# dt projection and softplus with heads on partitions, in a two-layer transformer block on eight cores

### Which function is being tuned?

```python
X = conv.reshape(B, L, NHEADS, HEADDIM)              # 8 heads of 64 channels, after conv and silu
dt = jnp.einsum('blhp,hp->blh', X, dt_w) + dt_b      # dt projection
dt = jax.nn.softplus(dt)
A = -jnp.exp(A_log)
decay = jnp.exp(dt[..., None] * A)
drive = dt[..., None] * Bp * X
...
s = d_t * s + b_t                                    # scan over the sequence
...
y = Cp * states + Dp * X
```

### What does the change do?

The dt weights become the stationary operand (each head's column copied four times, 128x32 per channel tile, zero outside the tile's heads), and X moves in float32. The result of channel tile j goes to PSUM partitions 32j to 32j+31, so that the four matmuls take four column tiles of the array, one bank, and each partition group holds its tile's heads; tokens run along the columns. Softplus then works on 128x256 or 128x512 elements, straight from PSUM, in two slices of pj. The spread is one float32 matmul per channel tile with 32 contraction rows (row tile j), issued in pairs into two banks; the bfloat16 parts, their transposes and their eviction go. The bias becomes a per-partition column. The strings ORDER and BANKS are drawn up anew for all engines (not shown).

```diff
     S_COLS += _c
 
 
-C_PARTS = [("sel_q", 2 * P), ("sel_g", HL), ("sel_dt", CT * P), ("sel_cw", RT * P)]
+C_PARTS = [("sel_q", 2 * P), ("sel_g", HL), ("sel_cw", RT * P)]
 C_AT = {}
 C_COLS = 0
 for _n, _c in C_PARTS:
...
     C_COLS += _c
 
 SEL_HALF = C_COLS // 2
+Q = P // CT
+HEAD_COLS = P + NH
 
 
 def selections():
-    c = np.zeros((3 * G, C_COLS), np.float32)
+    c = np.zeros((P, C_COLS + HEAD_COLS), np.float32)
 
     def put(name, k, width, column_of):
         for m in range(width):
...
     for j in range(2):
         put("sel_q", j, P, lambda m: j)
     put("sel_g", 0, HL, lambda m: min(m // R0, E0))
-    for j in range(CT):
-        put("sel_dt", j, P, lambda m: (P * j + m) // (INNER // NH))
     for j in range(RT):
         put("sel_cw", j, P, lambda m: (P * j + m) // F1)
+    for j in range(CT):
+        for m in range(P):
+            c[Q * j + (P * j + m) // (INNER // NH), C_COLS + m] = 1.0
+    for p in range(P):
+        c[p, C_COLS + P + p % NH] = 1.0
     return c
 
 
...
         _halves = range(-(-UNITS[_u] // 2))
         for _k in ([("T", 1, 0), ("T", 1, 1), ("h112", 0), ("route", 0), ("spread", 0), ("hw", 0)]
                    + [("out", h) for h in _halves] + [("T", 2, 0), ("T", 2, 1)] + [("pj", j) for j in range(CT)]
-                   + [("dtp", 0), ("dts", 0)] + [("dt", j) for j in range(CT)]):
+                   + [("dtp", 0)] + [("dt", j) for j in range(CT)]):
             _n += 1
             LIGHT[(_u,) + _k] = _n
         for _norm in range(2):
...
         ident = sb("ident", [P, P])
         identb = sb("identb", [P, P], BF16)
         sel = sb("sel", [3 * G, C_COLS], BF16)
+        heads = sb("heads", [P, HEAD_COLS])
+        dt_wide = sb("dt_wide", [P, CT, Q])
+        dt_bias = sb("dt_bias", [P, 1])
         zero = sb("zero", [P, 1])
         ones = sb("ones", [P, 1])
         eps = sb("eps", [P, 3, TT])
...
         top8 = [sb(f"top8{s}", [P, TT, G]) for s in three]
         idx8 = [sb(f"idx8{s}", [P, TT, G], U32) for s in three]
         mask = [sb(f"mask{s}", [P, 2, TT, G]) for s in three]
-        dt_pre, dt_ln = ([sb(f"{n}{s}", [P, TT, NH]) for s in range(SETS)] for n in ("dt_pre", "dt_ln"))
         prob = [sb(f"prob{s}", [P, TT, G]) for s in three]
         stat = [sb(f"stat{s}", [P, 3, TT]) for s in three]
         sm_stat = [sb(f"sm_stat{s}", [P, 3, TT]) for s in three]
...
         hw_ok, hw_hi, hw_lo = both("hw_ok", 1), both("hw_hi", 1), both("hw_lo", 1)
         pj_in, tap0, conv_ok, X_ok = both("pj_in", CT), both("tap0", CT), both("conv_ok", CT), both("X_ok", CT)
         hist_ok = both("hist_ok", 1)
-        dt_in, dt_log = both("dt_in", 1), both("dt_log", 3)
+        dt_in, dt_log, dt_ok = both("dt_in", 1), both("dt_log", 3), both("dt_ok", 1)
         decay_ok, drive_ok = both("decay_ok", CT), both("drive_ok", CT)
         scan_ok, carry1_ok = both("scan_ok", CT), both("carry1_ok", CT)
         mine_y_ok = both("mine_y_ok", CT)
...
         logits = [Signal(sem, f"logits{s}", 1) for s in three]
         soft_in, soft_exp = ([Signal(sem, f"{n}{s}", 1) for s in three] for n in ("soft_in", "soft_exp"))
 
-        parts_ok, partsT_ok = ([Signal(sem, f"{n}{s}", 1 if s == TS else 2) for s in three]
-                               for n in ("parts_ok", "partsT_ok"))
+        parts_ok, partsT_ok = ([Signal(sem, f"{n}{s}", 1) for s in three] for n in ("parts_ok", "partsT_ok"))
 
         t_full, t_z = sem("t_full"), sem("t_z")
         t_var, t_rstd, t_normed = (Signal(sem, n, 0) for n in ("t_var", "t_rstd", "t_normed"))
...
                 return z_ok[s].sem, LIGHT_Z[u, 1, j]
             signal, n = {"T": (xT_lo, 2 * (i - 1) + j + 1), "h112": (h_in, 1), "route": (logits, 1),
                          "spread": (partsT_ok, 1), "hw": (hw_ok, 1), "pj": (pj_in, j + 1), "dtp": (dt_in, 1),
-                         "dts": (partsT_ok, 2), "dt": (drive_ok, j + 1)}[name]
+                         "dt": (drive_ok, j + 1)}[name]
             return signal[s].sem, signal[s].at(u // SETS, n)
 
         banks.released = released
...
 
         def tail_bank(g, *tile):
             return bank[banks.place[("T", g) + tile]]
+
+        def dt_log_of(s, n):
+
+            return pj[s][:, CT - 2, HIST:HIST + n]
+
+        def dt_of(s, n):
+
+            return pj[s][:, CT - 1, HIST:HIST + n]
 
         def hidden_bank(which, u, i, kind):
             return bank[banks.place["H", which, u, i, kind]]
...
                     sp.dma_start(stage[:, 0:n], wpack[:, a:a + n]).then_inc(piece_in[k], 16)
                     if j == 1:
                         sp.dma_start(sm[:], small).then_inc(consts_in, 16)
+                        sp.dma_start(heads[:], sel_in[:, C_COLS:]).then_inc(consts_in, 16)
                         for half, stage in enumerate(sel_stages):
                             cut = slice(half * SEL_HALF, (half + 1) * SEL_HALF)
-                            sp.dma_start(stage[0:3 * G, 0:SEL_HALF], sel_in[:, cut]).then_inc(consts_in, 16)
+                            sp.dma_start(stage[0:3 * G, 0:SEL_HALF], sel_in[0:3 * G, cut]).then_inc(consts_in, 16)
                     yield
 
             merged(ORDER["SP"], {"A": chain_a(0), "B": chain_a(1), "L": chain_b(0), "R": chain_b(1), "T": chain_t(), "W": chain_w()})
...
                         yield
 
                     dst = claim(("B", u, "dtp", 0, 0))
+                    pe.wait_ge(X_ok[s].sem, X_ok[s].at(c, CT))
                     for j in range(CT):
-                        pe.wait_ge(X_ok[s].sem, X_ok[s].at(c, j + 1))
-                        for t in range(tiles):
-                            mm = pe.matmul(dst[:, t * NH:(t + 1) * NH], X[s][:, j, t * P:(t + 1) * P],
-                                           smc("dt_w", j * NH, NH), start=j == 0 and t == 0, stop=j == CT - 1,
-                                           skip_group_check=True)
-                        if j == CT - 1:
-                            mm.then_inc(full[s].sem, 1)
-                        yield
-                    dst = claim(("B", u, "dts", 0, 0))
-                    pe.wait_ge(parts_ok[s].sem, parts_ok[s].at(c, 2))
-                    spread(dst, parts[s], tiles).then_inc(full[s].sem, 1)
-                    yield
-                    for j in range(CT):
-                        dst = claim(("B", u, "dt", 0, j))
-                        if j == 0:
-                            pe.wait_ge(partsT_ok[s].sem, partsT_ok[s].at(c, 2))
-                        pe.matmul(dst[:, 0:n], selcols("sel_dt", j, P), partsT[s][:, 0:n], start=True,
-                                  stop=True).then_inc(full[s].sem, 1)
+                        mm = pe.matmul(dst[Q * j:Q * (j + 1), 0:n], dt_wide[:, j, :], X[s][:, j, 0:n], start=True, stop=True)
+                    mm.then_inc(full[s].sem, 1)
+                    yield
+                    for pair in range(0, CT, 2):
+                        dsts = [claim(("B", u, "dt", 0, j)) for j in (pair, pair + 1)]
+                        if pair == 0:
+                            pe.wait_ge(dt_ok[s].sem, dt_ok[s].at(c, 1))
+                        for j, dst in enumerate(dsts, pair):
+                            rows = slice(Q * j, Q * (j + 1))
+                            pe.matmul(dst[:, 0:n], heads[rows, 0:P], dt_of(s, n)[rows], start=True,
+                                      stop=True).then_inc(full[s].sem, 1)
                         yield
 
             def chain_t():
...
                         act.activation(Wh[:, a + at:a + at + m], stage[:, at:at + m], ACT.Copy, scale=WS).then_inc(piece_hi, 1)
                         yield
                     if j == 1:
-                        act.wait_ge(consts_in, 48)
+                        act.wait_ge(consts_in, 64)
                         table(EXP_LN)
                         act.activation(negA[:], smc("A_log"), ACT.Exp).then_inc(prep_a, 1)
                         yield
...
                         act.activation(X[s][:, j, 0:n], X[s][:, j, 0:n], ACT.Silu).then_inc(X_ok[s].sem, 1)
                         yield
 
-                    v = dt_ln[s][:, 0:tiles, :]
-                    act.wait_ge(dt_in[s].sem, dt_in[s].at(c, 1))
-                    act.activation(v, dt_pre[s][:, 0:tiles, :], ACT.Abs).then_inc(dt_log[s].sem, 1)
+                    v = dt_log_of(s, n)
+                    act.wait_ge(full[s].sem, LIGHT[u, "dtp", 0])
+                    act.wait_ge(prep_v, 1)
+                    if u < LAST:
+                        act.wait_ge(hist_ok[1 - s].sem, hist_ok[1 - s].at((u + 1) // SETS, 1))
+                    act.activation(v, light_bank(u, "dtp", 0, 0)[:, 0:n], ACT.Abs, bias=dt_bias[:]).then_inc(dt_log[s].sem, 1)
+                    yield
                     act.wait_ge(dt_log[s].sem, dt_log[s].at(c, 1))
                     table(EXP_LN)
                     act.activation(v, v, ACT.Exp, scale=-1.0).then_inc(dt_log[s].sem, 1)
...
                     table(EXP_LN)
                     act.activation(v, v, ACT.Ln, bias=1.0).then_inc(dt_log[s].sem, 1)
```

(71 more changed lines are left out.)

### What did one profiled run look like?

The page is one execution under the profiler, slowest core; times in us unless marked ns, Lnnn a source line. Parts: engine busy times, 40 slices in busy tenths (PEclk is TensorE's granted clock), DMA queues, the critical chain, the costliest instruction groups (busy, mean ns, idle before and its releaser), DMA issues.

```text
span 433.2 us, 7618 instructions; the slowest of 8 cores (422.8 to 433.2 us)
## 1 busy us (share of the span) xinstructions
PE 377.5 (87%) x2616; PEld 264.9 (61%) x2616; DVE 318.6 (74%) x920; ACT 305.4 (71%) x654; POOL 147.8 (34%) x200
## 2 busy tenths in 40 slices
PE   1754998899999999999997989979898899999884
PEld 0542876587756655675556677566667666656762
DVE  3688666977769975669799599982968978386633
ACT  4896999998569874585986765957665786464432
POOL 1245453356521257413214224331063032024223
PEclk9985788778888888899999899977699999699968
DMA  7960287000020000010000000000000000000100
GB/s 179 323 208 26 77 237 223 19 2 0 26 73 2 1 2 0 2 48 3 26 0 0 2 2 1 26 1 2 0 2 0 3 2 0 2 1 2 39 2 13
DMA packets 7135, 17.01 MB, mean 39 GB/s; under 512 B 648, under 2 KB 5384, under 8 KB 6584
## 3 DMA queue, kind: packets, MB, share of 16 engines
q1 hardware_dynamic: 7096, 16.52, 13.0%
HBM read 16.00 MB, written 0.52 MB: 38 GB/s over the span
## 4 chain that ended last, share of the span: by engine, by line
PE 51%; ACT 17%; DVE 16%; issue 6%; DMA 5%; POOL 5%; SPq 0%; POOLq 0%; DVEq 0%; ACTq 0%
PE bank L642 15%; PE bank L644 14%; PE bank L643 14%; ACT L926 6%; DMA pj<-in_wpack_dram 5%; PE bank L849 3%; DVE X L1427 3%; DVE drive L1474 2%; PE bank L660 2%; ACT X L1094 2%; ACT hTh L1037 1%; DVE drive L1468 1%; POOL hTl L1601 1%; ACT pj L1090 1%; ACT sg L1028 1%
## 5 line engine op out<-in xcount | busy, mean ns | idle before, releaser
L1601 POOL TENSOR_TENSOR hTl<-sg,hTh 128x256 f16<-128x256 f32 (+5 forms) x76 | 62.0, 819 | 182.2 <-ACT hTh L1037 182.2
L926 ACT ACT_TABLE_LOAD x60 | 77.0, 1283 | 17.6 <-PE bank L644 13.5
L642 PE MATMUL bank<-yTh,Wh 128*128 128x256 f16 (+1 forms) x192 | 67.2, 350 | 5.6 <-POOL yTl L1591 3.3
L644 PE MATMUL bank<-yTh,Wl 128*128 128x256 f16 (+1 forms) x192 | 67.3, 350 | 0.0
L643 PE MATMUL bank<-yTl,Wh 128*128 128x256 f16 (+1 forms) x192 | 67.3, 350 | 0.0
L642 PE MATMUL bank<-Wh,hTh 128*128 128x256 f16 (+1 forms) x184 | 53.3, 290 | 6.8 <-POOL hTl L1601 6.4
L1028 ACT ACTIVATE sg<-bank 128x256 f32<-128x256 f32 (+5 forms) x76 | 32.4, 428 | 37.1 <-PE bank L644 34.0
L1380 DVE SCALAR_TENSOR_TENSOR sg<-bank,sg 128x256 f32<-128x256 f32 (+5 forms) x76 | 35.9, 474 | 29.3 <-PE bank L644 20.3
L643 PE MATMUL bank<-Wl,hTh 128*128 128x256 f16 (+1 forms) x184 | 53.1, 289 | 0.0
L644 PE MATMUL bank<-Wh,hTl 128*128 128x256 f16 (+1 forms) x184 | 53.0, 288 | 0.0
L1427 DVE SCALAR_TENSOR_TENSOR X<-pj,sm,X 128x256 f32<-128x256 f32 (+1 forms) x72 | 42.3, 608 | 3.8 <-ACT X L1094 2.8
(11 more groups left out here) (187 smaller groups left out, 949.6 us busy)
## 6 DMA issues: line engine op xcount, KB each, us to landing
xa<-in_x_dram SPq DMA_DIRECT2D x8, 256.0 KB, 3.2
drive<-in_wpack_dram SPq DMA_DIRECT2D x2, 1024.0 KB, 10.4
mine_y<-in_wpack_dram SPq DMA_DIRECT2D x1, 1024.0 KB, 12.8
tok<-in_x_dram SPq DMA_DIRECT2D x4, 256.0 KB, 8.2
pj<-in_wpack_dram SPq DMA_DIRECT2D x1, 1024.0 KB, 15.4
tok<-in_x_dram SPq DMA_DIRECT2D x2, 512.0 KB, 5.1
X<-in_wpack_dram SPq DMA_DIRECT2D x1, 1014.0 KB, 16.0
pj<-in_wpack_dram SPq DMA_DIRECT2D x1, 896.0 KB, 6.4
```

What stands on the lines that cost most here:

```text
L642: pe.matmul(dst, lhs[0], rhs[0], start=first, stop=False, skip_group_check=True)
L644: return pe.matmul(dst, lhs[1], rhs[0], start=False, stop=last, skip_group_check=True)
L926: act.preload_act_table_set(functions)
L1601: pool.tensor_tensor(hTl[0:m, n % HR, 0:cols], sg_of(which, u, i)[0][0:m], hTh[0:m, n % HR, 0:cols], ALU.subtract).then_inc(h_lo, 1)
```

### How long did it take before?

| | before |
|---|---|
| median of 3 runs | 435.95 us (434.07 to 436.59) |
| profiled execution, time | 435.0 us |
| its span on the slowest core | 433.2 us |
| TensorE busy | 377.5 us |
| VectorE busy | 318.6 us |
| ScalarE busy | 305.4 us |
| GpSimd busy | 147.8 us |
| granted clock, this core | 0.876 |

### Faster or slower?

Change in run time: -4.7%.

| | before | after |
|---|---|---|
| median | 436.27 us (434.07 to 436.6, 4 runs) | 415.33 us (413.78 to 416.2, 4 runs) |
| profiled execution | 435.0 us, span 433.2 us | 415.8 us, span 414.0 us |
| TensorE busy, that core | 377.5 us | 346.2 us |
| granted clock, that core | 0.876 | 0.943 |

The ratio is 0.9526, 95% interval 0.9482 to 0.957: 20.9 us less, where 6 us less had been forecast.

A forecast was written before the change was run, and what follows sets the result against it. TensorE was taken to bound the kernel, busy 87% of the span with 51% of the chain. It gives up 10 us, 0.6 of that on the chain, the order adds nothing certain: 436 - 6 = 430 us, 8 in 10 between 421 and 439.

The forecast's parts named there:

- TensorE sheds 10 us of dt work: dt projection, spread and transposes on TensorE: 22.7 us go, about 12.5 us come with partial tile overlap.
- of that relief 0.6 lies on the chain of waits, so the kernel gains 6 us: TensorE's chain share over its busy share, 51/87, applied to the 10 us it gives up: 6 us gained.
- the account of softplus: Wide softplus adds about 5 us on ScalarE; evictions and VectorE's splitting fall away, so both engines end about level.
- the new order is worth nothing certain: The redrawn merge order of the engines' steps: given no certain worth in the forecast sum.
- the clock as a term: The forecast stated the profiled core's clock as 0.876 of full speed and gave no term for a change in it.
- The rival told of, 440 us because the tiles don't overlap: Tiles don't overlap, TensorE does 3.5 us more, wide softplus delays the decay: 440 us; slower was given 0.18.

### Why the forecast missed: right sign, a third of the size

**What brought the time down.** The new dt path and the newly drawn order bring it together, and neither brings it alone. With the new path in the old order the kernel took 437.4 us (436.0 before; ratio 1.003, interval 1.000 to 1.006). With the old path in the new order it took 433.1 us (ratio 0.992, interval 0.988 to 0.996). With both it takes 415.3 us. Between two cores of like clock, 0.954 before and 0.955 after, the span falls by 14.0 us (422.8 to 408.8): 8.4 us of TensorE work and 5.6 us of TensorE idle time. The new path in the old order removes the work, 7.7 us at the same clock, and gets 7.8 us of idle time back. What is left of the 20.9 us, some 7 us, lies in the clock of the slowest cores.

**Step: TensorE sheds 10 us of dt work.** Right in kind, a fifth too large. It was said that 22.7 us go and 12.5 us come. On the core at 0.954 the old projection, spread and transposes take 16.9 + 5.3 + 1.6 = 23.8 us; the new pair takes 5.6 + 10.0 = 15.6 us on the core at 0.955. That is 8.2 us less, and the engine as a whole is 8.4 us less busy. The column tiles were sized from the rows of float16 and float32 matmuls and do run side by side: eight records of 512 columns take 1.10 us, and 3.70 us with the tiles undone. The Trainium skill, "TensorE: Matmul & The Clock Gate", section "Why this matters for your kernels", has column tiles running concurrently, 2.38 times for three; the trace agrees, with 3.4 times for four. All that the projection saves comes from them: with the tiles undone it takes 16.7 us, as long as the old one. The row tiles overlap less: the four spread matmuls of a unit of 512 tokens, in pairs, take 2.30 us, and the spread as a whole 10.0 us where full overlap of the pairs had been put at 6.5 us.

**Step: of that relief 0.6 lies on the chain of waits, so the kernel gains 6 us.** It did not come through in the old order: the span at like clock went from 422.8 to 422.9 us. The price of TensorE time is not what failed. Undoing the column tiles adds 11 us of TensorE work and costs 7 to 10 us in the old order and about 8 us in the new one at like clock (3 and 5.9 us by the medians); 0.6 of 11 us is 6.6 us. What failed is the account of softplus. The forecast had put the wide softplus at about 5 us of ScalarE time and then cancelled it against the evictions and the splitting that go. In the old order it is not cancelled: softplus on 256 or 512 columns instead of 16 or 32 costs 3 to 5 us there at like clock (3.6 us by the medians, 437.4 against 433.8 us). The rest of the 7.7 us, some 3 to 5 us, stays open.

**Step: the new order is worth nothing certain.** This is the step that broke the forecast: it put the term at nothing without pricing it. With the new dt path in both, the old order gives 437.4 us and the new one 415.3 us, 22 us apart (14.1 us at like clock), with equal TensorE work (344.0 and 343.3 us): all of the 14.1 us but 0.7 us is idle time of TensorE. Where the order meets the dt path is shown in part. The decay of the last channel tile starts at 373.9 us before and at 374.2 us with the new path in the old order, but at 361.1 us with the new path in the new order: the old strings hold the state-space chain to its old times, whatever the dt path. In the new strings the old path waits: TensorE stands 8.4 us at its transposes and spread for VectorE and ScalarE, against 3.3 us at the spread of the new path, and its last decay starts at 379.5 us (core at 0.943). Moving these TensorE steps one or two places later hid more than half of these waits (3.8 us were left) and still made the kernel slower, by 9 us on cores of like clock, as the last decay started 8.5 us later. It might be thought that the old strings lose their time where they keep room for splitting, transposes and eviction, which the new path doesn't use. The trace doesn't show that: with the new path TensorE waits 4.8 us at the dt steps in the old order and 3.9 us in the new one, 0.9 of the 13.4 us; the rest lies at steps of other chains. Which places of the new strings bring it was not tried and stays open.

**Step left out: the clock as a term.** The forecast named 0.876 and then held it fixed. Before, cores 2, 3, 6 and 7 ran for about 142 us at 0.81 of full speed, between 26 and 186 us, and the slowest of them ended at 433.2 us where core 5, at 1.00 in that stretch but for dips to 0.50, ended at 422.8 us. After, no core has such a stretch, and the slowest ends 5.2 us behind the best-clocked. So about 5 us of the 19.2 us between the two profiled spans is clock. In every profile the cores with such a stretch are those with a mean clock under 0.90, and by this sign it goes with the order: it is there in 40 of the 46 executions in the old order (21 of 25 of the kernel before, 19 of 21 with the new path), in none of the 13 in the new order (four of the kernel after, five with the old path, four with the column tiles undone), and in five of six with the old path's TensorE steps moved later. Why these orders differ in it is open.

**The rival told of, 440 us because the tiles don't overlap**, did not come about. With the column tiles undone in the new order the kernel still takes 421.3 us, so that the rival would have missed the order too; in the old order with the tiles undone it takes 440.4 us.

### What carries over to other kernels?

In a kernel whose engines follow a fixed merged order, an algorithmic change and the order are one change: price the order as a term of its own, run the new code in the old order and the old code in the new one, and look at idle time beside busy time. A share of the chain prices work under the order in which it was read, roughly; it says nothing of what a redrawn order brings. Compare cores of like granted clock, and more than one pair of them, before a difference between slowest cores is explained.

### What did the runs show of the hardware?

- On all eight cores at once, half of them can run at 0.81 of 2.4 GHz, neither of the two levels (1.2 and 2.4 GHz), for some 150 us while the others stand at 1.00 but for short dips, and it costs 12 us of 419 us: in one execution of the new dt path in the old order with softplus narrowed to 16 or 32 columns, cores 2 and 3 ended at 419.0 and 418.1 us, cores 0, 1, 4 and 5 at 430 to 432 us. In the 10 us before it, from 56 to 66 us, TensorE on core 0 was busy for 8.6 us at a granted clock of 1.00. The Trainium skill, "TensorE: Matmul & The Clock Gate", section "Seeing it yourself", puts such a stretch down to a peak-current limit that takes a whole die to 13/16 once three of its cores run dense matmuls. The level agrees (0.81); the reach doesn't: here it took cores 2, 3, 6 and 7 in the profiled execution of the kernel before and 0, 1, 4 and 5 in this one, two of each die.
- Float32 matmuls overlap on column tiles: four of 512 columns, each with 32 stationary columns on a column tile of its own, take 1.10 us, and 3.70 us with 128 stationary columns each.
- For a projection to eight heads, float32 matmuls that load 128x128 of X to move eight columns of weights cost as much as those that move X past 128-wide weights: 64 of the first held TensorE for 16.9 us, 24 of the second for 16.7 us. Only with the weights cut to 32 columns, on four column tiles, do the 24 take 5.6 us.
